# Second attention: score tiles turned by VectorE and DMA, values held stationary

**Profiler page.** How to read it: one execution, slowest core, us unless ns; L and a number is a source line. 1 busy time by engine, 2 the same in 40 slices (tenths; PEclk the granted TensorE clock), 3 DMA queues, 4 the chain that set the end, 5 groups by cost and what they waited for, 6 DMA issues and landing times. The chain is left out here.

```text
span 1857.4 us, 29499 instructions
## 1 busy us (share of the span) xinstructions
PE 1789.8 (96%) x11303; PEld 1572.0 (85%) x11303; DVE 1410.2 (76%) x1797; ACT 873.6 (47%) x969; POOL 531.0 (29%) x258
## 2 busy tenths in 40 slices
PE   5999999999999799998999999999999999999999
PEld 4788888888788677887999999999999999987887
DVE  5789989999898747775677778777777777776553
ACT  4665665556566420102555555555555555541010
POOL 2343334333433300002233333333333333220000
PEclk9999999999999999999999999999999999999999
DMA  7000000000000202210000000000000000302332
GB/s 279 12 12 11 11 23 11 11 11 23 11 11 13 91 23 57 45 45 12 24 12 12 11 11 11 11 11 11 8 4 11 11 11 11 114 12 74 96 90 79
DMA packets 33561, 62.79 MB, mean 34 GB/s; under 512 B 4464, under 2 KB 22000, under 8 KB 33520
## 3 DMA queue, kind: packets, MB, share of 16 engines
q1 hardware_dynamic: 33520, 62.23, 10.6%
HBM read 39.15 MB, written 8.39 MB: 26 GB/s over the span
## 5 line engine op out<-in xcount | busy, mean ns | idle before, releaser
L39 PE MATMUL acc<-x_v_h,x_pt_h 128*128 128x258 f32 x1024 | 298.0, 291 | 0.0
L41 PE MATMUL acc<-x_v_h,x_pt_l 128*128 128x258 f32 x1024 | 289.0, 282 | 0.0
L40 PE MATMUL acc<-x_v_l,x_pt_h 128*128 128x258 f32 x1024 | 288.9, 282 | 0.0
L1384 ACT ACTIVATE x_pt_h<-turn 128x1024 fp32r<-128x1024 f32 x128 | 131.4, 1027 | 233.5 <-PE turn L1240 233.5
L40 PEld LDWEIGHTS acc<-x_v_l,x_pt_h 128*128 128x128 f32 x1024 | 194.3, 190 | 2.0
L39 PEld LDWEIGHTS acc<-x_v_h,x_pt_h 128*128 128x128 f32 x1024 | 193.5, 189 | 2.0
L41 PEld LDWEIGHTS acc<-x_v_h,x_pt_l 128*128 128x128 f32 x1024 | 193.5, 189 | 0.0
L1378 ACT ACTIVATE x_p<-work,x_smax 128x1024 f32<-128x1024 f32 x128 | 142.5, 1113 | 97.4 <-DVE x_smax L1467 97.3
L1472 DVE TENSOR_TENSOR x_pt_l<-turn,x_pt_h 128x1024 fp32r<-128x1024 f32 x128 | 156.0, 1219 | 41.9 <-ACT x_pt_h L1384 41.9
L297 POOL TENSOR_TENSOR a_qs<-a_qs,a_qrec 128x1024 f32<-128x1024 f32 x64 | 121.9, 1904 | 226.7 <-DVE a_qrec L556 226.7
L1467 DVE TENSOR_REDUCE x_smax<-work 128x1 f32<-128x1024 f32 x128 | 156.2, 1220 | 26.2 <-PE work L41 24.2
(11 more groups left out here) (258 smaller groups left out, 4537.0 us busy)
## 6 DMA issues: line engine op xcount, KB each, us to landing
stage<-in_ctx SPq DMA_DIRECT2D x32, 512.0 KB, 3.3
f_lands<-f_blocks SPq DMA_DIRECT2D x112, 128.0 KB, 2.7
X<-in_x SPq DMA_DIRECT2D x16, 512.0 KB, 10.7
w_rows<-in_L_ffn_W SPq DMA_DIRECT2D x16, 512.0 KB, 6.9
out<-X SPq DMA_DIRECT2D x16, 512.0 KB, 2.6
lora_a<-in_L_ffn_A SPq DMA_DIRECT2D x1, 1024.0 KB, 16.2
f_gbias<-in_L_ffn_bias SPq DMA_DIRECT2D x2, 512.0 KB, 3.6
lora_b<-in_L_ffn_lora_B SPq DMA_DIRECT2D x1, 512.0 KB, 4.2
```

Source lines behind the costliest of these rows:

```text
L39: eng.matmul(out, lh, rh, start=first, stop=False)
L40: eng.matmul(out, lh, rl, start=False, stop=False)
L41: return eng.matmul(out, ll, rh, start=False, stop=last)
L1384: act.activation(pt[t % 2][0][:].rearrange("p t n -> p (t n)"), flat(turn_ps[:]), ACT.Copy).then_inc(S["pt_head"], 1)
```

**Starting point.**

| what | value |
|---|---|
| median of 3 runs | 1860.3 us (1859.14 to 1860.9) |
| profiled execution | 1859.35 us, span 1857.4 us |
| PE busy | 1789.8 us (96%) |
| DVE busy | 1410.2 us (76%) |
| ACT busy | 873.6 us (47%) |
| POOL busy | 531.0 us (29%) |
| 1300 to 1400 us (second attention) | PE 99.98%, DVE 77.92%, ACT 57.42%, POOL 39.75%, granted clock 1.00, DMA share 0.03 |
| tile exponentials (`x_p`) in 1100 to 1500 us | 66 |
| `f_lands<-f_blocks` DMA, 128 KB each | median 2.7 us from issue to landing |

**Task.**

```python
qp = Wq @ instance_norm(layernorm(x)) + bq          # (128, 1024) per batch
kp = Wk @ instance_norm(ctx) + bk
sp = Ws @ ctx + bs_
attn = softmax(qp.T @ kp, axis=-1)                  # (1024, 1024)
mean = einsum('bnm,bvm->bvn', attn, sp)
mean_sq = einsum('bnm,bvm->bvn', attn, sp * sp)
std = sqrt(relu(mean_sq - mean * mean))
x = x + tanh(g_xattn[1]) * (instance_norm(ctx) * std + mean)
```

**Patch.** TensorE no longer transposes anything in the second attention. VectorE transposes each `p` tile in place in 32x32 blocks, and four DMAs of 128 KB put the blocks in place; the columns of `kp` are permuted to fit. ScalarE takes the head from the landed tile and GpSimd subtracts for the tail. The values are stationary and 256 columns of exponentials (a pair of tiles) move, so mean and squared mean come out with channels on partitions. The row sums come from the accumulation of the exponential's instruction; their reciprocals go through DRAM and are spread over all partitions by a DMA. The scores run two pairs of tiles ahead of the weighing. ScalarE squares the mean and normalizes the context; several `tensor_scalar` operations on VectorE become `scalar_tensor_tensor`. The diff is cut to its core:

```diff
+        p, pt = sb("p", [P, 2, N]), [two(f"pt{i}", [P, NT, 2, P]) for i in range(2)]
+        land = [env["lora_b"][:, 1], sb("land1", [P, N])[:]]
+        scale_k = sb("scale_k", [P, 2, 2])
+        smax, row_sum, rcp = sb("smax", [P, NT]), sb("row_sum", [P, 2, NT]), sb("rcp", [P, 2, NT])
+        rcp_all = [flat(env["x_raw"][:, 0:2]), sb("rcp_all1", [P, HALF])[:]]
+        ms, std = sb("ms", [P, 2, 2, HALF]), sb("std", [P, N])
         S = env["attention_sems"]
...
+            def move(g):
+                sp.wait_ge(S["p_blocks"], g + 1)
+                if g >= 2:
+                    sp.wait_ge(S["pt_tail"], g - 1)
+                for q in range(4):
+                    sp.dma_start(land[g % 2][:, HALF * q:HALF * q + HALF],
+                                 p[32 * q:32 * q + 32, g % 2, :]).then_inc(landed[g % 2], 16)
+            def write_sums(h):
+                sp.wait_ge(S["p_rec"], h + 1)
+                for n in range(2):
+                    t = 2 * (h % 4) + n
+                    sp.dma_start(env["sums"][h % 2, n].unsqueeze(1), rcp[:, h // 4 % 2, t:t + 1]).then_inc(
+                        S["sums_written"], 16)
+            def spread_sums(h):
+                sp.wait_ge(S["sums_written"], 32 * (h + 1))
+                if h >= 2:
+                    sp.wait_ge(S["pv_out"], h - 1)
+                sp.dma_start(rcp_all[h % 2], env["sums"][h % 2].rearrange("t n -> (t n)").unsqueeze(0).broadcast_to(
+                    [P, HALF])).then_inc(spread[h % 2], 16)
+            load_ctx(1)
...
+            spread_sums(4 * NB - 1)
+            sp.wait_ge(S["u_done"], NB - 1)
+            sp.wait_ge(S["pv_mm"], 4 * (NB - 1))
             load_lora(sp, env, 1)
-            sp.wait_ge(S["c_tail"], NB)
-            sp.wait_ge(S["knf_done"], NB)
             sp.wait_ge(S["sp_mm"], NB)
             sp.wait_ge(S["q_mm"], NB)
             sp.wait_ge(S["k_mm"], NB)
@@ -1185,156 +1222,129 @@
...
+            def tail_scores(b, t):
+                wait(pool, S["pt_head"], 8 * b + t + 1)
+                pool.tensor_tensor(pt_tiles(t, 1), landed_tiles(t), f32(pt_tiles(t, 0)), ALU.subtract).then_inc(
+                    S["pt_tail"], 1)
+            def variance(b, i):
+                wait(pool, S["mean2"], 4 * b + i + 1)
+                wait(pool, S["x_new"], b)
+                pool.tensor_tensor(std[:, cols(i)], ms[:, i % 2, 1], ms[:, i % 2, 0], ALU.subtract).then_inc(S["var"], 1)
+            def body(b, par, first, left):
+                for i in range(4):
+                    b_next, t = (b, 2 * i + 2) if i < 3 else (b + 1, 0)
+                    if i < 3 or left >= 1:
+                        tail_scores(b_next, t)
+                    if i >= 1:
+                        variance(b, i - 1)
+                    elif not first:
+                        variance(b - 1, 3)
+                    if i < 3 or left >= 1:
+                        tail_scores(b_next, t + 1)
+                    if left >= 1:
+                        if i == 0:
+                            tail(b + 1, xq, xq_land, "xq")
+                            tail(b + 1, kn, kn_land, "kn")
+                        if i == 1:
+                            tail_c(b + 1)
+                        if i == 2:
+                            tail_v(b + 1, 1 - par, 0)
+                        if i == 3:
+                            tail_v(b + 1, 1 - par, 1)
+                    elif i == 3:
+                        lora_scale_b(pool, env, lora)
+                        lora_tail_a(pool, lora)
+            tail_v(0, 0, 0)
+            tail_v(0, 0, 1)
+            tail_scores(0, 0)
+            tail_scores(0, 1)
+            paired(pool, body, NB, outside=3)
+            variance(NB - 1, 3)
...
+            def scores(b, t):
+                if t == 0:
+                    wait(pe, S["q_tail"], b + 1)
+                    wait(pe, S["k_tail"], b + 1)
+                wait(pe, S["p_exp"], 8 * b + t - 1)
                 for h in range(2):
                     mm = three_pass(pe, work_ps[t % 2][:, h], pair(qp, ALL, slice(t * P, (t + 1) * P)),
                                     pair(kp, ALL, slice(512 * h, 512 * h + 512)))
                 mm.then_inc(S["s_mm"], 1)
...
-            def weigh(b, t, par, tiles=range(NT)):
+            def weigh(b, i, par, tiles=range(NT)):
                 if tiles[0] == 0:
-                    wait(pe, S["pt_tail"], 8 * b + t + 1)
-                    wait(pe, S["pv_out"], 8 * b + t - 1)
-                for i in tiles:
-                    mm = three_pass(pe, acc_ps[:, t % 2, 0:VW], pair(pt[t % 2], ALL, i), pair(v[par], ALL, i),
-                                    first=i == 0, last=i == NT - 1)
+                    if i == 0:
+                        wait(pe, S["v_tail"], 2 * b + 2)
+                    wait(pe, S["pt_tail"], 8 * b + 2 * i + 2)
+                    wait(pe, S["pv_out"], 4 * b + i - 1)
+                (ph, pl), (vh, vl) = pt[i % 2], v[par]
+                for k in tiles:
+                    for e in range(2):
+                        out = acc_ps[:, i % 2, cols(e)]
+                        for n, (w, x) in enumerate(((vh, ph), (vh, pl), (vl, ph))):
+                            mm = pe.matmul(out, w[:, k, e, :], x[:, k].rearrange("p t n -> p (t n)"),
+                                           start=k == 0 and e == 0 and n == 0, stop=k == NT - 1 and e == 1 and n == 2)
                 if tiles[-1] == NT - 1:
                     mm.then_inc(S["pv_mm"], 1)
-            def turn_mean(b):
-                wait(pe, S["pv_out"], 8 * b + 8)
-                turn(work_ps[1], lambda i: mean_sq[:, 0, i, :]).then_inc(S["mean_turned"], 1)
-            def turn_std(b):
-                wait(pe, S["root"], b + 1)
-                turn(work_ps[0], lambda i: std[:, i * P:(i + 1) * P]).then_inc(S["std_turned"], 1)
-            def open_scores(b):
-                wait(pe, S["q_tail"], b + 1)
-                wait(pe, S["k_tail"], b + 1)
-                scores(0)
-                scores(1)
...
-                    if t == 5 and not last:
-                        wait(pe, S["p_exp"], 8 * b + 7)
-                        wait(pe, S["xq_tail"], b + 2)
-                        project(pe, env, 0, work_ps[0], xq, S["q_mm"])
-                    if t == 6 and not last:
-                        wait(pe, S["p_exp"], 8 * b + 8)
-                        wait(pe, S["kn_tail"], b + 2)
-                        project(pe, env, 1, work_ps[1], kn, S["k_mm"])
-                    if t == 0:
-                        wait(pe, S["v_tail"], 2 * b + 2)
-                        if first:
-                            wait(pe, S["edge_done"], 4)
-                    if t == 7 and not last:
-                        open_scores(b + 1)
-                        weigh(b, t, par, range(NT // 2 + 1))
-                        wait(pe, S["pt_tail"], 8 * b + 8)
-                        turn_scores(b + 1, 0)
-                        weigh(b, t, par, range(NT // 2 + 1, NT))
-                    else:
-                        weigh(b, t, par)
-            open_scores(0)
-            turn_scores(0, 0)
-            paired(pe, body, NB)
-            pe.wait_ge(S["pt_tail"], 8 * NB)
+            def body(b, par, first, left):
+                scores(b, 4)
+                scores(b, 5)
+                weigh(b, 0, par)
+                scores(b, 6)
+                scores(b, 7)
+                if left >= 1:
+                    wait(pe, S["sp_done"], b + 1)
+                    wait(pe, S["xq_tail"], b + 2)
+                    project(pe, env, 0, turn_ps, xq, S["q_mm"])
+                weigh(b, 1, par, range(NT // 2))
+                if left >= 1:
+                    wait(pe, S["q_tail"], b + 2)
+                    wait(pe, S["kn_tail"], b + 2)
+                    project(pe, env, 1, turn_ps, kn, S["k_mm"])
+                weigh(b, 1, par, range(NT // 2, NT))
+                if left >= 1:
+                    scores(b + 1, 0)
+                    scores(b + 1, 1)
+                    wait(pe, S["c_tail"], b + 2)
+                    project_values(pe, env, turn_ps, ch, S["sp_mm"])
+                weigh(b, 2, par)
+                if left >= 1:
+                    scores(b + 1, 2)
+                    scores(b + 1, 3)
+                weigh(b, 3, par)
+            for t in range(4):
+                scores(0, t)
+            paired(pe, body, NB, outside=3)
+            pe.wait_ge(S["sp_done"], NB)
             lora_turn_b(pe, lora, [turn_ps], ident)
-            turn_mean(NB - 1)
             pe.wait_ge(env["w_loaded"][1], 16 * NT)
+            pe.wait_ge(S["p_exp"], 8 * NB)
+            turn_w(pe, env, lora, 1, ident)
+            pe.wait_ge(S["pv_out"], 4 * NB)
             turn_w(pe, env, lora, 0, ident)
-            pe.wait_ge(S["x_mean"], NB)
-            turn_w(pe, env, lora, 1, ident)
-            turn_std(NB - 1)
             pe.wait_ge(lora["S"]["a_tail"], 1)
             pe.wait_ge(lora["S"]["b_tail"], 1)
             turn_w(pe, env, lora, 2, ident)
...
```

(225 more changed lines are left out.)

253 lines of the change are left out of this document (112 added, 141 removed).

**Forecast.** A pair loop of about 11 us, against TensorE's 10.15, was to set 44 us per batch: 16 times 4.5 saves 72 us, filling returns 8, so 1860 - 72 + 8 is about 1796 us; range 1755 to 1840.

**Effect.** Change in run time: +14.0%.

The kernel with the change takes 2122.82 us (median of 5 runs, 2111.55 to 2124.09) against 1860.15 us before: a ratio of 1.1402, 95% interval 1.1384 to 1.1419. It is 14% slower. The profiled execution took 2111.55 us, with a span of 2109.6 us.

The account below looks back on a forecast made before the run.

Parts of the forecast that it names:

- TensorE's own work: Second attention: removing all transposes takes 7.9 us per batch off TensorE, leaving a floor of 40.6 us.
- The totals of the other engines: Second attention, per batch: VectorE at 38 to 42 us; GpSimd gets 19 us on top of its 19.
- The move of a pair: DMA within the pair loop: 3 to 4 us, estimated from the 2.7 us of one 128 KB DMA.
- strongest way to the other side: DMAs landing after 7 us, VectorE adding 2 us: pair 12.5, batch 50, kernel about 1890 us; chance of slower 0.11.
- GpSimd's queue: Second attention: GpSimd takes over eight tails of about 2.4 us, 19 us per batch on top of its 19.
- The loop of a pair: Exponential, transposes, heads, DMA and squared mean: about 11 us per pair of tiles, against TensorE's 10.15 us.
- The two block transposes: VectorE's share of the pair loop: 4.0 us for two, at 2.0 us each by the feed-forward's row.
- Filling: Pipeline start, with two pairs ahead before the first weighing: gives back about 8 us.

Follow-up runs that it names:

- both reorderings: Row sums spread one pair later on SyncE and first variance put behind the odd tile's tail on GpSimd, against the changed kernel: 1977.7 us.
- the fastest kernel: Once-per-batch work moved in ScalarE's and VectorE's queues, against the kernel with both reorderings, TensorE's new order and one copy per tile: 1896.0 us.

**Why the prediction was wrong.**

A gain of 64 us was forecast (1796 us), and 263 us were lost (2123 us). The main cause: the change replaced TensorE's own transposes by a round trip of each pair of tiles through the in-order queues of five engines. Two waits that stand ahead of a move in SyncE's queue and ahead of a tail in GpSimd's, and the issue of eight DMAs, made that trip 13.8 us on average in three pairs of a batch and 22.4 us in the fourth, against the 10.15 us that TensorE needs by the prediction's count. Taking the two waits away (the inverted row sums spread one pair later by SyncE, the first variance of a batch put behind the odd tile's tail on GpSimd) gave back 145 us, from 2122.8 to 1977.7. One plain copy in place of four DMAs for a tile gave another 53 us (1924.2), in a kernel that leaves out the placing of the blocks. Together that is 199 of 263.

**TensorE's own work: right.** The prediction took 7.9 us per batch of transposes off TensorE, to a floor of 40.6 us. In the kernel with one copy per tile the weighing's matmuls of 256 columns start every 0.118 us (42 of them from 1339.83 to 1344.80 us), as against 0.120 us for those of 258 columns before. At the full clock these matmuls did not become dearer. The totals of the other engines were foreseen too: VectorE, put at 38 to 42 us per batch, was busy 36.8 (229.72 of 400 us), and GpSimd, put at 38, was busy 35.0.

**The move of a pair, put at 3 to 4 us: the term that failed first.** It was sized by the landing of one DMA of 128 KB (2.7 us). A pair needs eight of them from one queue, each holding it for about 0.62 us (2.5 us for four), so from the first issue at 1333.51 to the head of the odd tile at 1341.38 it is 7.9 us. The prediction named a case close to this as its strongest way to the other side (landing after 7 us, and 2 us more of VectorE's work between the transposes), but made it a pair of 12.5 us and a kernel of 1890 us, and gave all slower cases together a chance of 0.11. There its sum was wrong as well: the loop was added up to 11 us with 3 to 4 us for the landing, so 3 to 4 us more and 2 us more make 16 to 17 us, or 64 to 68 us per batch, and by its own rule a kernel of about 2116 to 2180 us. The 64 us per batch that were measured lie there partly by chance, since they are made of other parts (a wait for sums, and one pair of 22 us). The Trainium skill, in "DMA: Bandwidth & Descriptors", section "Issuing engines are not separate DMA queues", says that issuing from several engines saves only the sequencer's time for starting a DMA, "usually small relative to the DMA itself". Here it was not small: 0.62 us each, and 2.5 us for a tile, whose DMAs land 2.9 to 3.6 us after their issue (medians of the two slots).

**The row sums: not in the sum at all.** They were not priced. Two writes of 0.5 KB take 6.4 us to land, and in SyncE's order the spread that waits for them stood ahead of the next move, whose tile had been turned 2.7 us before. The Trainium skill, in "DMA: Bandwidth & Descriptors", section "Anatomy of one DMA", says that a DMA engine does not wait on semaphores; the wait is held by the issuing sequencer. The trace agrees: SyncE's queue stood 169.7 of 400 us at the instruction that spreads the sums. With the spread one pair later the kernel took 2055.7 us, 67 us less.

**GpSimd's queue: costed as work, not as order.** The prediction added up its 19 + 19 us per batch, and its busy time is indeed no limit. But the first variance of a batch waits for the previous batch's update of `x`, up to 17.1 us, and the tail of the odd tile stood behind it, and behind the tail the landing slot, the move, the head and the next exponentials. With the two swapped the kernel took 2023.6 us, 99 us less.

**The loop of a pair, put at 11 us: that it would pace the kernel was right, its parts were not.** That the next exponentials wait behind the heads was seen. The two block transposes were put at 4.0 us and took 2.4; in an ordinary pair (exponentials from 1328.32 us, the next from 1342.65) only the first of them, 1.2 us, lies ahead of the moves. With the two waits gone and one copy per tile, one pair of a batch does last 11.0 us, but the equality with the forecast is chance: there an operation of 3.08 us, which belongs to the deviation and comes once per batch, stands on VectorE between the two transposes, and the odd tile's move starts 4.15 us behind the even one's. That kernel's timeline of VectorE:

```profile
1310.37 1.25 DVE L1519 STREAM_TRANSPOSE x_p<-x_p 128x1024 f32<-128x1024 f32 x1 [3.82 <-ACT x_p L1406]
1311.54 3.08 DVE L1543 SCALAR_TENSOR_TENSOR x_std<-x_std 128x1024 f32<-128x1024 f32 x1
1314.53 1.23 DVE L1519 STREAM_TRANSPOSE x_p<-x_p 128x1024 f32<-128x1024 f32 x1
```

Other pairs carry other work of once per batch in the same queues: ScalarE stands up to 5.7 us in front of the context's load, ahead of heads whose tiles have landed, and the heads of the projections stand between exponentials and heads. With a part of that work moved the kernel fell by another 31 us (1927.4 to 1896.0). That edit was measured only with one copy per tile, in a kernel that leaves out the placing of the blocks.

**Filling, put at 8 us, is an emptying of 24 to 27 us.** The first exponential starts no later than before (876.28 against 876.66 us). But behind the last one two tiles still have to travel and two pairs to be weighed, and the low-rank preparation of the next stage waits in GpSimd's queue behind them: 246.1 us from the last exponential to the end, where it was 219.2. The timeline of the kernel after shows TensorE's idle times in brackets:

```profile
1871.90 0.58 PE L1306 MATMUL acc<-x_pt_h,x_v_h 128*128 128x256 f32 x1 [11.89 <-POOL x_pt_l L1241]
...
1895.93 1.94 PE L753 MATMUL turn<-ident,l_b_scaled 128*128 128x128 f32 x8 [8.77 <-POOL l_b_scaled L732]
```

**The clock: a cost that the sum did not have.** Of 64.0 us per batch TensorE is idle for 15.8 (98.93 of 400 us, and 6.25 batches in them) and busy for 48.2, which is 7.6 us more than its floor of 40.6, at a mean granted clock of 0.85. After idle times the granted clock is lower: no matmul ran from 1288 to 1296 us, and in the next 4 us the granted clock is 0.50. The weighing's first 256-column matmuls behind it (from 1300.01 us) start 0.21 us apart, the later ones 0.12. Over 16 batches the 7.6 us make an estimated 122 us more of TensorE's busy time. This is an upper bound for what the clock costs, since short idle times between close matmuls may count as busy, and a slower TensorE delays the kernel only where the pair waits for it. The clock rose as the waits went: 0.85, then 0.90 with both reorderings, and 0.95 in the fastest kernel. No run changed the clock alone, so what it costs by itself is not shown. The Trainium skill, "TensorE: Matmul & The Clock Gate", Part 1, says that the gated clock is the default and that activity releases it, with two states only. The trace agrees: stretches of 4 us show 0.50 or 1.00, or a value between, and the matmuls of the weighing start at one of two distances, 0.21 or 0.12 us.

**What stays open.** Projections moved behind the weighing on TensorE gave nothing (9 us more, and 3 with one copy per tile), and exponentials ahead of the heads made the kernel slower (2057.3 us against 1977.7, with four slots of `p` 2028.2). The fastest kernel (1896.0 us, without the placing of the blocks) stays 36.7 us above the kernel before and 100 us above the forecast, and this rest was not told apart. Two rivals were left untested. One is the pair of landing slots: with one copy per tile SyncE's queue still stands 239.5 of 400 us, in 61 waits, until GpSimd's tail has freed a slot, and no kernel had a third one. The other is the moves issued from two queues, which would keep the real data path.

**What to carry to other kernels.**

When work leaves the engine that binds for a path over other engines and DMA, add up the round trip of one item: every issue on the queue (count times its length, not the landing of one), every wait that stands ahead of it in each in-order queue, and compare it with the time that the binding engine needs per item in flight; putting one engine's work first can cost time where the other queues wait for what it now does later (80 us here). Small transfers with a wait behind them belong behind the moves that the next step needs, not ahead. And when a wait is removed, look at the waits again before adding up gains: here 67 and 99 us alone were 145 together, and three further edits (TensorE's order, exponentials first, four slots) gave nothing or cost 51 to 80 us.

**What was not expected of the hardware.**

- Four DMAs of 128 KB that place blocks hold SyncE's queue 2.5 us, one plain copy of 512 KB 0.47 us, and the one lands in about 3 us.
- A write of 0.5 KB from one column of 128 partitions to DRAM takes 6.4 us to land, longer than 128 KB within SBUF (2.9 to 3.6 us). The context's load of 512 KB lands after 10.3 us where it follows the moves, and the context loads of the same size in the first attention after a median of 3.3 us.
- The transpose in 32x32 blocks of 128x1024 fp32 takes 1.23 us in place and in order, and 2.01 us with the permuted patterns of the feed-forward stage.
- The normalization of `x` on VectorE took 2.35 us as `tensor_scalar` before, and takes 3.24 us on average as `scalar_tensor_tensor` in 1200 to 1600 us of the changed kernel. Where it took 3.14 us (from 1331.87 us), GpSimd's subtraction beside it took 2.39; in the kernel with one copy per tile it took 1.33 us (from 1351.56 us), and the subtraction beside it 3.39. In each of the two places one was slow. In the same way VectorE's update of `x` by the mean (128x256) took 0.51 us on average in the changed kernel and 1.4 in the fastest one. The cause was not tested.
